# A transformer block with experts on one core: both pairs of logits of a tile of keys in one block, first loads from two queues, setup as a stream of its own

## The chip, the cores and the metric

The kernel runs on one core of a Trainium2 chip. The metric is the time of one execution on the device in microseconds (us), the median of several runs. A core has TensorE for matmuls (its matmul rows are called PE, its weight loads PEld), VectorE (DVE), ScalarE (ACT), GpSimd (POOL) and SyncE (SP, which here issues transfers), 16 DMA engines, SBUF with 128 partitions, and PSUM with 8 banks of 128x512 float32, into which TensorE writes.

## The reference

Input x is 8 batches of 512 positions with two signals of 64 channels. The output has 513 tokens of 128 channels for each batch.

```python
# tokens: four small attentions (8 channels), two to each signal
attn = lambda q, k, v: softmax(q @ k.T / sqrt(8)) @ v          # 512x512 logits
ecg_out = attn(ecg@w4, pcg@w5, pcg@w6) + alpha * attn(ecg@w1, ecg@w2, ecg@w3)
pcg_out = attn(pcg@w10, ecg@w11, ecg@w12) + gamma * attn(pcg@w7, pcg@w8, pcg@w9)
h = concat([cls_tok, concat([ecg_out, pcg_out], -1)], 1)       # 513 tokens x 128
# heads: 8 heads of 64, sigmoid instead of softmax, values are the normalised rows
n = layernorm(h); q = split(n@Wq) / 8; k = split(n@Wk)
h = h + sigmoid((q + rel_content_bias) @ k.T) @ split(n)
# experts: each token to its best 2 of 8, 128 -> 512 -> 128
n = layernorm(h); p = softmax(n@Wr + br); two largest of p are kept
h = h + sum over the two of p[e] * (relu(n@W1[e] + b1[e]) @ W2[e] + b2[e])
```

## The kernel before

The program is one list of steps, `PLAN`. Every engine walks this list from its start and does its own part of each step (TensorE the matmuls, ScalarE and VectorE what reads PSUM, GpSimd the indirect transfers, SyncE the loads), and waits on semaphores for the parts of others. So the order of `PLAN` is the order on every engine, and an engine that waits in a step holds back all its later steps.

`PLAN` is made by `plan()` from streams, which are texts of step names. A step is a kind, a number and a batch. The streams of a batch:

- `TOKENS`: `k`, `q`, `v` (projections), `max0..7` (logits of a query tile and two of the four attentions; VectorE takes the maximum, ScalarE sums the exponentials in `den`), `neg`, `shift` (the maxima go into the queries), `rcp`, `exp0..7` (logits of a tile of keys again, ScalarE exponentiates 128x1024 into `xe`), `av0..7` (these times the values, into the bank `Y`), `ot` (copy of that bank), `norm`, `ln1`, `xT`, `xp` (normalise and transpose).
- `PROJ`: `tk`, `tq`, and `qp`, `kp` (queries and keys of two heads, as a high and a low part).
- `HEADS`: `tanh0..15` (a pair of logits: two heads of one tile of 128 keys, six 64-row matmuls into two PSUM slots, then one tanh of 128x1024 by ScalarE into the ring `te`; sigmoid is worked out from tanh), `use0..7` (the four heads of one tile of keys times their values, four 128x32 matmuls into the bank `AC`), `at` (copy of that bank). `use i` reads what `tanh 2i` and `tanh 2i+1` left.
- `ROUTE`, `SCHED`: `mix` (adds the heads' output), layer norm, router, the two best experts, the place of each row, and the table of tiles of rows for each expert.
- experts: `ft`, `fu`, `fy` for each of 72 tiles of 128 rows (transpose, first and second layer). The weights of a tile (578 KB) and its rows come by loads that SyncE issues in steps `ldw` and `ldr`, after the `fy` of an earlier tile. After the last `use` the step `kept` issues seven loads of weights for the last experts.
- `CLASS`: the class tokens, and `setup0..5`: work done once, on the heads' weights and the class token (transposes of the weights, high and low parts, the constants that `tk` needs).

`weave()` (line 179) gives each step of a stream a due time: the stream's span in `SPANS` (in batches), shared out by the steps' lengths in `LENGTH` and `LONG`. It then takes, again and again, the step due first whose `needs()` are done. Lengths and spans are numbers that set the order, not durations. In the list before, setup's steps stand at fixed places in the first token stream, `FIRST_HALF`. `SHARE` says how many expert tiles are done by the end of each batch.

Six of PSUM's eight banks are a ring of slots, `W` (line 358), given out in the order of `PLAN` by `places()`: `max`, `exp` and `tanh` take two, most other steps one, and TensorE waits until the slot's last reader is through. `Y` and `AC` are the other two banks. Setup's results go through the bank `Y` (`S = Y`, line 369).

At the start SyncE issues `FIRST` (constants, `wqk`, `wv`), then the first `xin`, then ten smaller loads (`SMALL`) and the copies that lay out the experts' weights. TensorE's first `k` (line 1144), ScalarE (613) and VectorE (778) all wait for the whole of `FIRST`.

Names of matmul lines in the profile: L1147 `k`, L1151 `q`, L1154 `v`, L1163 `max`, L1168 `shift`, L1177 `exp`, L1228 `av`, L1183 `norm`, L1188 `xT`, L1129 to L1131 the triples of `tk`, `tq`, `qp`, `kp`, L1206 `tanh`, L1218 `use`, L1235 to L1237 `mix`, L1258 `ft`, L1266 `fu`, L1271 `fy`; setup is L1082 to L1107.

## Time and profile before

| | |
|---|---|
| median of 3 runs | 789.66 us (787.76 to 795.16) |
| profiled execution | 791.34 us |
| its span in the trace | 788.4 us |
| TensorE matmuls busy | 672.7 us, 85% of the span |
| weight loads busy | 411.7 us, 52% |
| ScalarE, VectorE busy | 451.1 us (57%), 388.1 us (49%) |
| GpSimd busy | 169.0 us (21%) |
| moved by DMA | 72.02 MB, 91 GB/s on the mean |

The span runs from the first instruction of the profile to its last. Matmuls overlap, so a row's length is longer than its distance to the next row's start. TensorE's granted clock is a share of full speed: 1.0 is the higher of its two levels, 2.4 GHz, 0.5 the lower, 1.2 GHz, and a value between is a mean over time.

### The profile page before, as it was taken

The page shows a single profiled execution, that of the slowest core. Times are in us where ns is not written, and L with a number is a line of the kernel's source. Part 1 is how long each engine was busy: PE and PEld are TensorE (multiplying, and loading weights), DVE is VectorE, ACT ScalarE, POOL GpSimd, SP SyncE. Part 2 cuts the span into 40 slices and gives each one's busy share as a digit, 9 for nine tenths or more (in the row PEclk, how much of TensorE's full clock was granted, in tenths as well). Part 3 has the DMA queues.
Part 4 walks back from the last instruction along what each step waited for, and adds up shares of the span by engine and source line. Part 5 has one row for each costly group of instructions (what it writes and reads, how often), then busy time and mean ns, then how long its engine had stood idle before and what let it go on. Part 6 is the DMA issues. An engine that isn't in the chain of part 4 may idle for free.

```text
span 788.4 us, 12669 instructions
## 1 busy us (share of the span) xinstructions
PE 672.7 (85%) x3950; PEld 411.7 (52%) x3950; DVE 388.1 (49%) x1187; ACT 451.1 (57%) x907; POOL 169.0 (21%) x202
## 2 busy tenths in 40 slices
PE   5785799889879989998999899989999997679850
PEld 3633433543534364456545654565467667678750
DVE  3515623751575376347634763476346634623325
ACT  1542785676487567745775577567755663225430
POOL 2000000004103000422041104110412443344330
PEclk9577699879979997999799979997999999769995
DMA  8500000000000601222032202220224458745948
GB/s 231 121 0 2 13 1 1 14 1 28 1 14 27 209 15 38 65 71 72 23 99 71 78 19 93 75 71 15 93 73 122 128 186 295 236 133 162 292 146 318
DMA packets 35759, 72.02 MB, mean 91 GB/s; under 512 B 7092, under 2 KB 18910, under 8 KB 35696
## 3 DMA queue, kind: packets, MB, share of 16 engines
q1 hardware_dynamic: 30112, 60.64, 25.6%
q0 software_dynamic: 4416, 8.48, 3.1%
q10 hardware_dynamic: 1168, 2.10, 0.7%
q8 instruction: 33, 0.54, 0.3%
q14 instruction: 30, 0.25, 0.1%
HBM read 60.03 MB, written 16.42 MB: 97 GB/s over the span
## 4 chain that ended last, share of the span: by engine, by line
PE 63%; issue 14%; DVE 9%; ACT 7%; DMA 3%; POOL 3%; SPq 1%; POOLq 0%; DVEq 0%; ACTq 0%
PE W L1206 12%; PE W L1266 8%; PE W L1271 7%; PE AC L1218 7%; PE Y L1228 5%; ACT W L635 4%; DVE nm L932 3%; PE W L1129 3%; PE W L1131 2%; PE W L1130 2%; POOL Xs L569 2%; PE W L1177 2%; PE W L1147 2%; PE W L1154 2%; PE W L1151 2%
## 5 line engine op out<-in xcount | busy, mean ns | idle before, releaser
L643 ACT ACTIVATE te<-W 128x1024 f32<-128x1024 f32 x128 | 131.5, 1031 | 47.6 <-PE W L1206 46.0
L1206 PE MATMUL W<-qk 64*128 64x512 f32 x768 | 132.6, 454 | 14.0 <-ACT W L635 12.2
L698 ACT ACTIVATE hs<-W,fw 128x128 f32<-128x128 f32 x260 | 74.4, 369 | 87.7 <-PE W L1266 85.9
L606 POOL DMA_INDIRECT Z<-ys,fr x72 | 72.0, 1000 | 231.6 <-DVE ys L1059 219.2
L1206 PEld LDWEIGHTS W<-qk 64*128 64x128 f32 x768 | 68.8, 200 | 53.2 <-issue 21.1
L635 ACT ACTIVATE W<-W,nm 128x512 f32<-128x512 f32 x128 | 84.8, 668 | 16.2 <-DVE nm L932 15.6
L1266 PE MATMUL W<-fx,fw 128*128 128x128 f32 x520 | 77.2, 295 | 15.6 <-issue 12.2
L629 ACT ACTIVATE xe<-W 128x1024 f32<-128x1024 f32 x64 | 65.1, 1030 | 34.4 <-PE W L1177 34.4
L932 DVE TENSOR_REDUCE nm<-W 128x2 f32<-128x1024 f32 x64 | 75.9, 1223 | 14.9 <-PE W L1163 13.9
L1266 PEld LDWEIGHTS W<-fx,fw 128*128 128x128 f32 x520 | 68.5, 204 | 27.2 <-issue 26.1
L569 POOL DMA_INDIRECT Xs<-rows,posu x64 | 61.6, 963 | 95.9 <-DVE posu L773 78.5
L1271 PE MATMUL W<-fw,hs 128*128 128x128 f32 x520 | 74.3, 289 | 2.5 <-ACT hs L698 1.1
L1218 PE MATMUL AC<-te,vz 128*32 128x512 f32 x512 | 74.3, 654 | 2.3 <-ACT te L643 2.3
L1271 PEld LDWEIGHTS W<-fw,hs 128*128 128x128 f32 x520 | 67.5, 202 | 10.6 <-issue 7.5
L539 POOL TENSOR_TENSOR sm<-sm,con 128x4 f32<-128x4 f32 x16 | 16.6, 1036 | 227.6 <-DVE sm L728 227.6
L1057 DVE TENSOR_TENSOR ys<-W,fw 128x128 f32<-128x128 f32 x65 | 18.9, 290 | 93.6 <-PE W L1271 90.8
L1228 PE MATMUL Y<-xe,v 128*64 128x512 f32 x256 | 64.2, 621 | 0.5 <-ACT xe L629 0.4
L1163 PE MATMUL W<-kz,qs 32*128 32x512 f32 x128 | 38.3, 643 | 21.1 <-ACT W L635 18.4
L957 DVE TENSOR_TENSOR x<-W,den 128x256 f32<-128x256 f32 x16 | 6.8, 424 | 77.9 <-PE W L1183 61.1
L1163 PEld LDWEIGHTS W<-kz,qs 32*128 32x128 f32 x128 | 15.5, 235 | 43.3 <-ACT W L635 30.4
L1050 DVE COPY fx<-W 128x128 f32<-128x128 f32 x72 | 20.6, 287 | 34.5 <-PE W L1258 33.8
L1177 PE MATMUL W<-qs,kz 32*128 32x512 f32 x128 | 29.7, 510 | 2.5 <-DVE cc L822 1.2
(237 smaller groups left out, 973.0 us busy)
## 6 DMA issues: line engine op xcount, KB each, us to landing
fw<-fwd SPq DMA_DIRECT2D x65, 578.0 KB, 4.4
fr<-Xs SPq DMA_DIRECT2D x72, 65.0 KB, 2.2
fwd<-in_w SPq DMA_DIRECT2D x2, 2048.0 KB, 15.1
qk<-Z SPq DMA_DIRECT2D x8, 512.0 KB, 7.8
...
Z<-ys,fr POOLq DMA_INDIRECT x72, 3.6
```

What stands on the lines that cost most here:

```text
L569: g.indirect_dma_start(Xs, bass.IndirectOffsetOnAxis(ap=posu[:, k, t:t + 1], axis=0), rows[:, k, t, :], None).then_inc(xs_done[n], 16)
L606: g.indirect_dma_start(Z, bass.IndirectOffsetOnAxis(ap=fr[:, i % RBUF, P:P + 1].bitcast(U32), axis=0), ys[:, i % YBUF, :], None, bounds_ch ...
L629: a.activation(xe[:, at:at + 2, :], W[:, slot(s):slot(s) + 2, :], ACT.Exp).then_inc(w_read[slot(s)], 1)
L635: ins = a.activation(W[:, slot(s, r), :], W[:, slot(s, r), :], ACT.Exp, bias=nm[:, t, c0:c0 + 1], accum_out=den[:, t, k, r:r + 1])
L643: a.activation(te[:, at:at + 2, :], W[:, slot(s):slot(s) + 2, :], ACT.Tanh, scale=0.5 * float(DK) ** -0.5).then_inc(w_read[slot(s)], 1)
L698: ins = a.activation(hs[:, i % 2, f, :], W[:, slot(s), tile(f)], ACT.Relu, bias=weights_of(i)[:, FW_B1 + f:FW_B1 + f + 1])
L932: v.tensor_reduce(nm[:, t, c0:c0 + ROWS + 1:ROWS], W[:, slot(s):slot(s) + 2, :], AX_X, ALU.max, negate=True).then_inc(max_ready, 1)
L1206: ins = mm(W[:, slot(s, r), :], kp[head, j, tile(t)], qp[head, j, :], start=part == 0, stop=part == 2)
L1218: ins = mm(AC[band, :], vz[:, n % 2, t, H // HALVES * k + j, :], te[:, (4 * group + j) % TRING, :], start=t == 0, stop=t == LT - 1)
L1228: ins = mm(Y[r * C:(r + 1) * C, :], v1[:, t * ATT + 2 * k + r, :], xe[:, (2 * pair + r) % XRING, :], start=t == 0, stop=t == LT - 1)
L1266: ins = mm(w[:, tile(f)], weights_of(i)[:, f * P:(f + 1) * P], fx[:, i % 2, :], start=True, stop=True)
L1271: ins = mm(w[:, 0:D], hs[:, i % 2, f, :], weights_of(i)[:, FW_W2 + f * P:FW_W2 + (f + 1) * P], start=f == 0, stop=f == FB - 1)
```

## The change

Five things are changed, and the arithmetic stays the same.

1. `HEADS` has the two pairs of a tile of keys next to each other (`tanh2 tanh3`), the `use` of the tile before them right behind (`use0`). The numbers in `LENGTH`, `LONG` and `SPANS` are others, so the weave is another in all batches.
2. `FIRST` no longer holds `wqk`. ScalarE's queue issues `wqk`, then the two loads of `FIRST`; SyncE starts with `xin`. `k` waits for `wqk` and `xin`, `v` for `FIRST`.
3. Setup is a stream, `SETUP`, with a span of its own. `needs()` puts `setup1` before `av0`, `setup2` before `norm0`, `setup5` before `tk0` of batch 0, and `setup0` after `v1`.
4. Setup's results from `setup1` on go through the bank of the heads (`S = AC`), only those of `setup0` through `Y`. `rcp` of batch 0 waits for the smaller loads.
5. `SHARE` ends with 37 instead of 36.

```diff
-FIRST_HALF = parse("""
-    k q v0 setup0 v1 max0 max1 max2 max3 setup1 max4 max5 max6 max7 setup2 neg shift setup3 rcp setup4 setup5
-""" + EXPS)
+SETUP = parse("setup0 setup1 setup2 setup3 setup4 setup5")
 HEADS = parse("""
-    tanh0 tanh1 tanh2 use0 tanh3 tanh4 use1 tanh5 tanh6 use2 tanh7 tanh8 use3 at0 tanh9 tanh10 use4 tanh11 tanh12 use5
-    tanh13 tanh14 use6 tanh15 use7 at1
+    tanh0 tanh1 tanh2 tanh3 use0 tanh4 tanh5 use1 tanh6 tanh7 use2 tanh8 tanh9 use3 at0 tanh10 tanh11 use4 tanh12 tanh13 use5
+    tanh14 tanh15 use6 use7 at1
 """)
...
-SPANS = {'proj': (-0.036, 0.519), 'heads': (0.205, 1.029), 'tokens': (0.055, 0.972), 'route': (1.06, 1.539), 'experts':
-         (-0.04, 1.114), 'class': (-0.658, -0.109), 'last route': (0.127, 0.363), 'last gap': (0.05, 0.556)}
-SHARE = [0, 5, 11, 17, 23, 36]
+SPANS = {'first': (-0.695, -0.22), 'setup': (-0.512, -0.064), 'proj': (-0.034, 0.518), 'heads': (0.205, 1.029), 'tokens':
+         (0.055, 0.972), 'route': (1.06, 1.552), 'experts': (-0.041, 1.12), 'class': (-0.756, -0.15), 'last route': (0.104,
+         0.38), 'last gap': (0.106, 0.517)}
+SHARE = [0, 5, 11, 17, 23, 37]
...
     if k == "tk":
-        return [("xp", 0, n)] + [("mix", 0, n - 2)] * (n > 1)
+        return [("xp", 0, n)] + [("mix", 0, n - 2)] * (n > 1) + [("setup", 5, 0)] * (n == 0)
+    if (k, i, n) == ("av", 0, 0):
+        return [("setup", 1, 0)]
+    if (k, i, n) == ("norm", 0, 0):
+        return [("setup", 2, 0)]
+    if (k, i) == ("setup", 0):
+        return [("v", 1, 0)]
...
-    streams = [([(k, i) for k, i in FIRST_HALF], 0, -0.6, 0.0)]
+    streams = [(TOKENS, 0, *span("first", 0)), (SETUP, 0, *span("setup", 0))]
...
-        S = Y
+        S, S0 = AC, Y
-        FIRST = ((con[:, 0:C_W], A["consts"][:, 0:C_W]), (wqk[:], A["wqk"]), (wv[:], A["wv"]))
+        FIRST = ((con[:, 0:C_W], A["consts"][:, 0:C_W]), (wv[:], A["wv"]))
...
         def _(sp):
-            for dst, src in FIRST:
-                sp.dma_start(dst, src).then_inc(first_in, 16)
             sp.dma_start(xin[:], A["xT"][0]).then_inc(xin_ready, 16)
...
         def _(act):
             a = nc.scalar
+            act.dma_start(wqk[:], A["wqk"]).then_inc(wqk_in, 16)
+            for dst, src in FIRST:
+                act.dma_start(dst, src).then_inc(first_in, 16)
             act.wait_ge(first_in, 16 * len(FIRST))
...
+            dve.wait_ge(wqk_in, 16)
+            v.tensor_scalar(wqk[:, 0:P], wqk[:, 0:P], float(DQ) ** -0.5, None, ALU.mult).then_inc(wq_ready, 1)
             dve.wait_ge(first_in, 16 * len(FIRST))
-            v.tensor_scalar(wqk[:, 0:P], wqk[:, 0:P], float(DQ) ** -0.5, None, ALU.mult).then_inc(wq_ready, 1)
...
                 elif kind == "rcp":
+                    if n == 0:
+                        dve.wait_ge(consts_in, 16 * len(SMALL))
...
                     if n == 0:
-                        pe.wait_ge(first_in, 16 * len(FIRST))
+                        pe.wait_ge(wqk_in, 16)
                     wait(pe, xin_ready, 16 * (n + 1))
...
                 elif kind == "v":
+                    if n == 0:
+                        pe.wait_ge(first_in, 16 * len(FIRST))
```

Of the numbers, `tanh` goes from 2.85 to 1.08, `use` from 3.3 to 8.0, `exp` stays at 2.32, `fy` goes from 4.2 to 1.9, `setup` from 0.74 to 3.15; `LONG` grows from 23 entries to 42. What they do is seen in the order. The first place is TensorE at the start, in batch 0's token steps, where line numbers of the change are 12 to 14 higher. Before:

```order
L1154 MATMUL W<-wv,xin 128x256 x2
L1082 MATMUL AC<-con,te 128x64 x8
L1085 MATMUL Y<-biasT,te 128x1 x8
...
L1163 MATMUL W<-kz,qs 128x512 x8
L1089 MATMUL Y<-con,hc 128x1
...
L1168 MATMUL W<-con,nm 128x128 x4
L1100 MATMUL Y<-kc,te 128x1 x8
L1102 MATMUL Y<-qc,te 128x1 x8
L1106 MATMUL Y<-cc,tq 128x1
L1107 MATMUL Y<-cc,tk 128x1
L1177 MATMUL W<-qs,kz 128x512 x6
```

Now:

```order
L1177 MATMUL W<-kz,qs 128x512 x16
L1182 MATMUL W<-con,nm 128x128 x4
L1094 MATMUL AC<-con,te 128x64 x8
L1097 MATMUL Y<-biasT,te 128x1 x8
L1191 MATMUL W<-qs,kz 128x512 x6
L1101 MATMUL AC<-con,hc 128x1
L1242 MATMUL Y<-xe,v 64x512 x4
...
L1197 MATMUL W<-con,ot 128x128 x8
L1112 MATMUL AC<-kc,te 128x1 x8
L1114 MATMUL AC<-qc,te 128x1 x8
L1202 MATMUL W<-con,x 128x128 x4
```

All sixteen matmuls of the maxima (now L1177) stand together, `setup0` (L1094, L1097) comes after the shift, `setup1` (L1101) after three `exp`, and `setup3` (L1112, L1114) between `norm` and `xT`. `setup2` stands just ahead of `norm`.

The second place is TensorE in batch 0's heads, around the maxima of batch 1. Before (L1206 is `tanh`, L1163 `max`, L1218 `use`, L1168 `shift`):

```order
L1206 MATMUL W<-qk 128x512 x6
L1163 MATMUL W<-kz,qs 128x512 x10
L1206 MATMUL W<-qk 128x512 x6
L1163 MATMUL W<-kz,qs 128x512 x6
L1206 MATMUL W<-qk 128x512 x6
L1218 MATMUL AC<-te,vz 32x512 x4
L1168 MATMUL W<-con,nm 128x128 x4
```

Now (L1220 is `tanh`, L1177 `max`, L1232 `use`, L1182 `shift`):

```order
L1220 MATMUL W<-qk 128x512 x12
L1177 MATMUL W<-kz,qs 128x512 x16
L1220 MATMUL W<-qk 128x512 x12
L1232 MATMUL AC<-te,vz 32x512 x4
L1182 MATMUL W<-con,nm 128x128 x4
```

The maxima are no longer parted by a pair of logits, and two pairs stand ahead of them and two behind. In batches 4 to 6 a `fu` stands between the last `max` and `tanh2` and an `fy` between `use0` and `shift`; in batch 3 a `fu` stands between `use0` and `shift`. The rest of the heads changes alike: twelve matmuls of `tanh`, then `use`.

The third place is SyncE's queue at the end of the last batch's heads, ahead of the seven loads of `kept` (L488, now L494). A TENSOR_LOAD reads a number of the schedule and carries the wait; `fw` are weights, `fr` rows; `sc_done k` comes when an earlier tile's output has been written, and there are eight of these. Before:

```order
L475 DMA fw<-fwd 128x1156
L460 TENSOR_LOAD sched [waits sc_done1]
L460 ISA x2
L461 ISA
L461 DMA fr<-Xs 128x130
L488 DMA qk<-fwd 128x1156 [waits w_ready]
L488 DMA qk<-fwd 128x1156 x6
```

Now:

```order
L481 DMA fw<-fwd 128x1156
L466 TENSOR_LOAD sched [waits sc_done0]
L466 ISA x2
L467 ISA
L467 DMA fr<-Xs 128x130
L494 DMA qk<-fwd 128x1156 [waits w_ready]
L494 DMA qk<-fwd 128x1156 x6
```

The wait ahead of the seven loads is that of tile 32 instead of 33, and the weights of tile 39, which stood ahead of them, now stand behind.

## Rows read from the trace of the kernel before

**Rows 1.** The page's chain that ended last: share of the span by engine.
```profile
PE 63%; issue 14%; DVE 9%; ACT 7%; DMA 3%; POOL 3%; SPq 1%; POOLq 0%; DVEq 0%; ACTq 0%
```

**Rows 2.** Stretches: busy us (count) of PE, PEld, DVE, ACT, POOL; PEclk, DMA, GB/s.
```profile
0.00:69.00 69.00, 43.87 (x191) 26.46 (x191) 26.33 (x66) 23.80 (x49) 5.72 (x14) 0.72 0.41 101
...
432.60:511.00 78.40, 74.26 (x432) 42.29 (x431) 43.53 (x133) 52.60 (x102) 17.29 (x20) 0.93 0.22 66
...
650.60:703.30 52.70, 36.77 (x267) 35.41 (x263) 23.50 (x106) 16.16 (x55) 23.34 (x26) 0.83 0.72 242
```

**Rows 3.** Timeline of the first loads: start, length, engine, line, [idle before, releaser].
```profile
2.14 0.43 SPq L440 DMA_DIRECT2D xin<-in_xT  x1
...
5.11 0.23 DVE L779 TENSOR_SCALAR wqk<-wqk 128x128 f32<-128x128 f32 x1 [5.11 <-DMA wv<-in_wv]
...
7.61 2.12 PE L1147 MATMUL W<-xin,wqk 128*128 128x512 f32 x2 [7.61 <-DMA xin<-in_xT]
```

**Rows 4.** The timeline of setup among batch 0's token steps.
```profile
13.57 1.90 PE L1085 MATMUL Y<-biasT,te 64*128 64x1 f32 x16
...
17.77 3.49 DVE L932 TENSOR_REDUCE nm<-W 128x2 f32<-128x1024 f32 x3
...
31.84 0.16 DVE L806 COPY kc<-Y 64x8 f32<-64x8 f32 x1 [2.28 <-PE Y L1095]
...
34.28 3.57 PE L1100 MATMUL Y<-kc,te 64*128 64x1 f32 x16
...
35.79 0.69 DVE L942 TENSOR_TENSOR qs<-qs,kk 128x512 fp32r<-128x512 f32 x1
...
37.72 3.55 PE L1102 MATMUL Y<-qc,te 64*128 64x1 f32 x16
...
44.05 1.65 PE L1177 MATMUL W<-qs,kz 32*128 32x512 f32 x6 [1.18 <-DVE cc L822]
```

**Rows 5.** The timeline of TensorE's two waits after batch 0's values.
```profile
58.72 1.07 PE L1183 MATMUL W<-con,ot 128*128 128x128 f32 x8 [0.78 <-ACT ot L649]
...
65.86 1.08 PE L1188 MATMUL W<-con,x 128*128 128x128 f32 x4 [6.07 <-DVE x L732]
```

**Rows 6.** TensorE's timeline: two pairs in a row, one beside an expert, an expert alone.
```profile
127.54 1.65 PE L1206 MATMUL W<-qk 64*128 64x512 f32 x12
...
641.68 0.96 PE L1206 MATMUL W<-qk 64*128 64x512 f32 x6
642.57 1.16 PE L1266 MATMUL W<-fx,fw 128*128 128x128 f32 x8
...
646.71 0.96 PE L1206 MATMUL W<-qk 64*128 64x512 f32 x6
...
660.28 1.06 PE L1266 MATMUL W<-fx,fw 128*128 128x128 f32 x8
```

**Rows 7.** TensorE's timeline around the maxima, and two groups of the page on ScalarE.
```profile
445.89 0.96 PE L1206 MATMUL W<-qk 64*128 64x512 f32 x6
...
462.45 1.50 PE L1168 MATMUL W<-con,nm 128*128 128x128 f32 x8
...
L643 ACT ACTIVATE te<-W 128x1024 f32<-128x1024 f32 x128 | 131.5, 1031 | 47.6 <-PE W L1206 46.0
...
L635 ACT ACTIVATE W<-W,nm 128x512 f32<-128x512 f32 x128 | 84.8, 668 | 16.2 <-DVE nm L932 15.6
```

**Rows 8.** Timelines of SyncE, TensorE and VectorE in the gap before the last experts.
```profile
656.43 4.46 SPq L488 DMA_DIRECT2D qk<-fwd  x7
...
689.71 8.33 SPq L482 DMA_DIRECT2D Xs<-blank  x8
...
672.27 2.04 PE L1266 MATMUL W<-fx,fw 128*128 128x128 f32 x8 [4.55 <-issue]
...
676.06 0.29 DVE L1057 TENSOR_TENSOR ys<-W,fw 128x128 f32<-128x128 f32 x1 [7.67 <-PE W L1271]
...
703.36 0.45 PE L1258 MATMUL W<-con,fr 128*128 128x128 f32 x1 [5.16 <-DMA fr<-Xs]
```

More of the change, by code:

```diff
@@ L129 @@
 CLASS = parse("cls0 clp0 cls1 cls2 clp2 cls3 clp3 cls4 cls5 clp5 cls6")
-LENGTH = {'k': 2.5, 'q': 2.0, 'v': 3.6, 'max': 0.56, 'neg': 2.5, 'shift': 5.5, 'rcp': 1.1, 'exp': 2.32, 'av': 1.04, 'ot':
-          0.0, 'norm': 3.0, 'ln1': 5.0, 'xT': 3.0, 'xp': 3.06, 'tk': 1.01, 'tq': 0.85, 'qp': 0.7, 'kp': 1.0, 'tanh': 2.85,
-          'use': 3.3, 'at': 0.0, 'mix': 1.55, 'mid': 3.0, 'lnb': 4.0, 'yT': 2.55, 'logits': 2.38, 'topa': 2.12, 'topb':
-          2.33, 'topc': 5.0, 'topd': 2.19, 'rank': 2.4, 'pos': 1.25, 'scha': 0.52, 'schb': 1.08, 'schc': 1.27, 'schd': 0.9,
-          'cls': 3.77, 'clp': 0.52, 'setup': 0.74, 'ft': 2.69, 'fu': 2.07, 'fy': 4.2}
@@ L141 @@
-SHARE = [0, 5, 11, 17, 23, 36]
+LENGTH = {'k': 2.5, 'q': 2.0, 'v': 3.6, 'max': 0.25, 'neg': 2.5, 'shift': 5.5, 'rcp': 0.33, 'exp': 2.32, 'av': 0.73, 'ot':
+          0.0, 'norm': 3.0, 'ln1': 5.0, 'xT': 3.0, 'xp': 3.06, 'tk': 0.82, 'tq': 0.82, 'qp': 0.59, 'kp': 1.05, 'tanh': 1.08,
+          'use': 8.0, 'at': 0.94, 'mix': 1.66, 'mid': 1.28, 'lnb': 5.6, 'yT': 2.55, 'logits': 2.72, 'topa': 1.96, 'topb':
+          2.18, 'topc': 6.2, 'topd': 5.02, 'rank': 1.1, 'pos': 2.54, 'scha': 0.19, 'schb': 1.0, 'schc': 1.92, 'schd': 0.92,
+          'cls': 11.78, 'clp': 1.4, 'setup': 3.15, 'ft': 2.69, 'fu': 2.07, 'fy': 1.9}
@@ new lines @@
+LONG = {('v', 1): 4.0, ('max', 7): 3.6, ('av', 0): 0.0, ('av', 2): 0.48, ('av', 4): 0.0, ('av', 6): 0.0, ('av', 7): 3.0,
+        ('tanh', 2): 0.0, ('tanh', 4): 0.0, ('tanh', 8): 0.0, ('tanh', 10): 0.1, ('tanh', 12): 0.0, ('tanh', 14): 0.0,
+        ('kp', 1): 3.4, ('v', 2): 6.32, ('v', 7): 1.36, ('exp', 0): 3.3, ('exp', 2): 0.86, ('tanh', 1): 6.0, ('qp', 4): 0.2,
+        ('qp', 1): 0.26, ('kp', 7): 14.62, ('v', 6): 3.46, ('kp', 6): 3.52, ('qp', 6): 6.08, ('kp', 5): 4.22, ('tanh', 0):
+        0.0, ('tanh', 3): 0.2, ('tanh', 5): 0.0, ('tanh', 6): 0.28, ('tanh', 7): 0.0, ('tanh', 9): 0.0, ('tanh', 11): 0.0,
+        ('tanh', 13): 0.0, ('tanh', 15): 0.0, ('use', 6): 3.5, ('av', 14): 5.9, ('av', 5): 0.8, ('max', 15): 2.15, ('qp',
+        15): 5.1, ('exp', 15): 2.2, ('v', 10): 0.0}
@@ L1084, in setup @@
                     for h in range(H):
-                        ins = mm(S[:, h:h + 1], wkT[:, h, :], biasT[0:DK, h:h + 1], start=True, stop=True)
+                        ins = mm(S0[:, h:h + 1], wkT[:, h, :], biasT[0:DK, h:h + 1], start=True, stop=True)
                     ins.then_inc(setup_pe, 1)
```

8 lines of the change are left out of this document (2 added, 6 removed).

## The prediction, made before the changed kernel ran

> **What bounds the kernel now.** I read the chain of work that ended last, then the busy time stretch by stretch, then the timeline of the stretches that the change touches. The chain [rows 1] is TensorE's for 63% of the span, and VectorE, ScalarE and DMA have 19% together: a change that lets TensorE get through its list sooner shows, one on another engine shows only where TensorE waits for it. The stretches [rows 2] tell where it waits. In the first 69.0 us, before any head of batch 0 can start, TensorE is busy 43.9 us and its granted clock is 0.72. In a middle batch (432.6 to 511.0) it is busy 74.3 of 78.4 us: only fewer or cheaper matmuls help there. In the gap after the last head (650.6 to 703.3) it is busy 36.8 of 52.7 us, and something else sets the length.
>
> The profiled execution took 791.34 us, 2.94 more than its span; the median of the runs is 789.66, so the sum below stands 1.7 us above it. I count no change in the 2.94.
>
> **First loads.** Before, xin is issued at 2.14, as the fourth on SyncE's queue, and the first matmul waits for it until 7.61; the three loads ahead of it were in at 5.11 [rows 3]. Now xin is first on SyncE and wqk first on ScalarE, and K needs these two only. Between a gain of nothing (all loads interleave) and 3.1 us (384 KB in by 4.5, which is later than the three loads' 582 KB suggest) I take 2.4. ScalarE's first activation follows K's matmul, so it comes earlier by about as much. The Trainium skill speaks against this part: "DMA: Bandwidth & Descriptors", section "Issuing engines are not separate DMA queues", says that transfers from several engines share the same 16 DMA engines and interleave, and only the time to issue is saved. By it the term would be 1.3 us (xin's issue moves by three issues, 0.43 us each in [rows 3]) and the sum 1.1 us higher. No row here has two queues loading at once; what the change also does, waiting for less, the rule does not touch.
>
> **Setup taken out of the first token steps.** TensorE's L1085, 1.90 us, stands between the two value matmuls and goes (1.9). From the first maximum's reduction at 17.77 to the end of setup2's wait at 31.84 there are 14.1 us; eight maxima at ScalarE's pace, two activations of 0.668 us each [rows 7], are 10.7: 3.4 go. The shifted queries are ready at 36.48 (35.79 + 0.69), but the first logits start at 44.05, behind 3.57 + 3.55 us of setup3 and what follows: 7.6 go [rows 4]. Together 12.9.
>
> It comes back in four places. setup1 now waits on TensorE, ahead of the first use of values, for VectorE's setup0, which stands behind the reciprocal: I take 1.9 us, the nearest row being L1085's, between 0 and 2.5. setup2 stands between the last values and norm0; VectorE waited 2.28 us for it [rows 4], and 0.78 us of the place is a wait for ScalarE already [rows 5]: 1.5 (0 to 2.8). setup3, 7.1 us at a granted clock that was low then, goes into TensorE's wait of 6.07 us for the normalised rows [rows 5]: 0.5 (0 to 1.1). setup4 and 5 now stand ahead of tk and cost what L1177 waited for them, 1.2 [rows 4]. Together 5.1. **Loads and setup: -2.4 - 12.9 + 5.1 = -10.2 us**, between -4 and -14.
>
> **Blocks of one tile shape.** I went through the order of both programs and counted how often two neighbouring TensorE steps differ in tile shape (64-row logits of the heads, 128x32 and 128x64 values, 32-row logits and maxima, full 128x128): 409 times before, 304 now. The 105 that go are 31 in batches 0 to 2, 55 in 3 to 6 and 19 in 7. The price is in [rows 6]: a pair of logits alone takes 0.89 us from its start (641.68) to the next step's (642.57), two pairs in a row are listed with 1.65 where one has 0.96, so the second costs 0.69: 0.20 less. An expert's first layer is listed with 1.16 alone and 1.06 in a run of full-size tiles, 0.10 less. I take 0.20 for each change that goes, at the higher clock: 21.0 us if all of it counted.
>
> It does not all count. In the stretch of the eight maxima, 445.89 to 462.45 [rows 7], TensorE waits for ScalarE anyway; two of the removed changes lie there in each of the seven batches that carry the next one's tokens: 2.8 us hidden. In batches 3 to 6 a tile's first layer now stands between the last maximum and the shift, at the lower of the two clocks: 2.04 us where it takes 1.06 elsewhere [rows 8, 6], 1.0 lost in each, 4.0. In batches 0 to 2 the values of heads no longer stand between the last values and norm0, so the 0.78 us wait for the copy returns [rows 5]: 2.3. **Blocks: -21.0 + 2.8 + 4.0 + 2.3 = -11.9 us**, between 0 and -18.
>
> **The gap.** SyncE issues seven loads of 578 KB for kept weights at 656.43. The load of the next tile's weights stands behind them, TensorE stops for 4.55 us before 672.27, and VectorE stands 7.67 us at that tile's second layer, with the last batch's routing queued behind it, until 676.06. After that the routing, the blanks (689.71) and the first row load (703.36) follow one another [rows 8]. In SyncE's new order one tile's loads fewer stand ahead of the seven, and the wait just before them is for a tile one earlier. A tile with its two logits and values takes 5.0 us there (641.68 to 646.71, [rows 6]), so the seven start that much earlier against the last use. The first layer that waits for weights behind them is now that of the tile before, and comes no sooner, so the stall of 4.55 mostly closes. I take 4.5, between 0 and 6.5. One tile's first layer more or less before the gap is work that only changes place. **Gap: -4.5 us.** From the first row load on, the order is the same.
>
> Sum: 791.3 - 10.2 - 11.9 - 4.5 = 764.7; I say 765.
>
> **Rivals.** *ScalarE takes the blocks back.* Two pairs in a row ask ScalarE for 2 x 1.031 us [rows 7] and TensorE is through in 1.58 (0.89 + 0.69); with three pairs of PSUM slots TensorE would wait for a free slot where it changed shape before. That takes the 11.9 away: 791.3 - 10.2 - 4.5 = 777 (773 to 781). For it: 0.48 us per block over 64 blocks is 31 us, more than the gain. Against: after each block come values or an expert tile that need no new slot. This is the Trainium skill's point in "TensorEngine Tiling (Array Packing)", section "Performance Considerations": tiling does not speed up the evacuation of PSUM; in this trace ScalarE is still the shorter one in the chain [rows 1].
>
> *Setup and gap give nothing.* The setup chain shows in full at tk and the routing finds another wait (the loads of kept weights land no earlier): 791.3 - 4 - 11.9 = 775 (771 to 780).
>
> *All three at their better ends:* 791.3 - 13 - 18 - 6.5 = 754 (749 to 758).
>
> *Slower: the clock falls sooner.* Ahead of the maxima both pairs are now done, so nothing of size interrupts eight maxima, and both next pairs, the values and the shift come after. If the granted clock drops earlier there and stays at the lower level through the work that follows, each microsecond of TensorE work at the higher level counts double. It decides from 26.6 / 7 = 3.8 us lost per batch with tokens; with 5 it is 764.7 + 35 = 800. For it: the first layer at 2.04 us after a wait [rows 8]. Against: middle batches keep 0.93 with that stretch in them [rows 2].
>
> *The change doesn't do what it says:* the count of shapes is not what costs time and the freed setup only uncovers the loads: no change, 789 (785 to 792).
>
> **Chances.** Forecast 0.54 (757 to 773), ScalarE 0.18, setup and gap 0.07, better ends 0.10, no change 0.06, slower 0.05. The likeliest time is 765. The range 752 to 781 holds the forecast, nearly all of the two cases at 775 and 777, and half of the better ends: 0.83. A measurement here can tell about 1%, 7.9 us. Faster by more than that, under 781.8: 0.54 + 0.18 + 0.07 + 0.10 less a little of the 777 case's upper edge, 0.88; within 1%: 0.07; slower: 0.05.
>
> **What would show it.** In the profile of the changed kernel: the first logits of batch 0's tokens (44.05 before) near 30, and the whole first stretch about 10 us shorter; the two pairs as rows of twelve matmuls, about 1.65 us listed, without idle time ahead of most of them; middle batches of about 76 us instead of 78.4; the stall of 4.55 us gone or short, and the blanks starting some 34 us after the last use of values instead of 39. I am wrong if rows of twelve matmuls carry waits for ScalarE, if the stretch of maxima grows by more than 3 us, or if VectorE stands at the class tokens' routing for the scatter of batch 6, which is queued nearer to it now.

## The result: 0.965 of the time before, and the profile after

The changed kernel takes 762.21 us (median of 4 runs, 759.72 to 765.99), the kernel before 789.16 beside it (median of 4): ratio 0.9649, 95% interval 0.9585 to 0.9712. In a later comparison on another chip it is 0.9676 (0.9649 to 0.9703). The profiled execution took 762.46 us with a span of 760.5, 28.9 us less than the profiled execution before; 26.6 had been predicted, and the medians are 27.0 apart.

The chain of waits, first. Against [rows 1] TensorE has 66% instead of 63, ScalarE 11 instead of 7, "issue" 8 instead of 14.

```profile
PE 66%; ACT 11%; issue 8%; DVE 7%; DMA 3%; POOL 3%; SPq 1%; POOLq 0%; ACTq 0%; DVEq 0%
```

Then the stretches: from, to, length, then busy time (count) of TensorE, its weight loads, VectorE, ScalarE and GpSimd, granted clock, DMA share, GB/s. Of the changed kernel: the first stretch, batches 0 to 6 together, batch 5 alone, batch 7, the gap.

```profile
0.00:56.52 56.52, 42.95 (x191) 26.72 (x191) 26.37 (x64) 23.52 (x49) 5.73 (x14) 0.71 0.46 123
...
56.52:568.94 512.42, 459.87 (x2631) 258.71 (x2631) 272.18 (x781) 342.76 (x625) 91.00 (x107) 0.91 0.16 47
...
412.33:490.58 78.25, 72.10 (x434) 43.62 (x432) 43.16 (x132) 52.14 (x101) 17.60 (x21) 0.91 0.22 67
568.94:628.43 59.49, 58.50 (x448) 43.60 (x446) 33.43 (x143) 37.65 (x83) 25.10 (x31) 1.00 0.52 158
628.40:677.16 48.76, 35.47 (x292) 33.88 (x288) 24.18 (x110) 17.57 (x61) 24.32 (x27) 0.95 0.82 274
```

Two stretches of the kernel before that [rows 2] does not have, batches 0 to 6 and batch 7:

```profile
69.00:585.89 516.89, 476.07 (x2631) 256.03 (x2631) 273.46 (x780) 344.90 (x628) 91.32 (x107) 0.92 0.16 47
...
585.89:650.64 64.75, 63.76 (x453) 44.32 (x453) 33.87 (x145) 38.75 (x80) 24.36 (x30) 0.97 0.47 144
```

The first stretch is 12.5 us shorter, batches 0 to 6 are 4.5 shorter, batch 7 is 5.3, the gap 4.0 (52.7 to 48.8), the experts behind it 1.7 (85.0 to 83.3), and 1.0 lies outside the span: 29.0, which is 28.9 but for rounding. The line to look at is that of batches 0 to 6. With as many matmuls, 2631 (one use more and one second layer less than before), TensorE is busy 16.2 us less and stands idle 11.7 us more (40.8 to 52.6): the matmuls did become cheaper, and of what they saved three quarters went into waits.

Which waits, the view of who waited for whom tells (engine, tile and line, releaser: total us, times, longest), over batches 0 to 6. Before:

```profile
PE W L1163 <- ACT W L635: 12.7, 19, 1.6
PE W L1206 <- ACT W L635: 12.2, 12, 1.6
...
PE W L1206 <- issue: 1.6, 4, 0.5
```

After:

```profile
PE W L1177 <- ACT W L644: 30.9, 35, 2.6
PE W L1220 <- issue: 4.7, 9, 0.7
...
PE W L1197 <- ACT ot L658: 3.1, 4, 0.8
PE W L1202 <- DVE x L741: 2.6, 3, 0.9
...
PE W L1220 <- ACT W L644: 2.0, 4, 0.5
```

Waits for ScalarE in the maxima and the pairs of logits among them go from 24.9 to 32.9 us. Waits for the copy of the values' bank ahead of `norm` (L1197) appear with 3.1, those for x ahead of `xT` (L1202) grow from 0.6 to 2.6, and unexplained ones in front of the logits grow by 3.1; the 2.3 us for `te` ahead of the uses go.

The stretch of maxima in batch 5, TensorE's timeline (start, length, line, tiles, [idle before, releaser]); it answers to [rows 7]:

```profile
428.44 1.67 PE L1220 MATMUL W<-qk 64*128 64x512 f32 x12
430.04 1.06 PE L1261 MATMUL W<-wr,yT 128*128 128x8 f32 x8
...
434.54 0.79 PE L1177 MATMUL W<-kz,qs 32*128 32x512 f32 x2 [2.38 <-ACT W L644]
...
441.14 2.07 PE L1280 MATMUL W<-fx,fw 128*128 128x128 f32 x8 [0.46 <-ACT W L644]
443.15 2.93 PE L1220 MATMUL W<-qk 64*128 64x512 f32 x12
...
448.28 1.06 PE L1182 MATMUL W<-con,nm 128*128 128x128 f32 x8
```

From the first logits to the shift it is 19.84 us instead of 16.56. One pair of logits and a first layer more lie in it, but no pair stands between the maxima; TensorE waits 2.38 us there and four times 0.55, and then works at the lower clock (granted clock 0.50 from 441.1 to 446.0): 2.07 for the first layer, 2.93 for two pairs that take 1.67 elsewhere.

The first stretch, TensorE, against [rows 3, 4, 5]:

```profile
4.18 2.12 PE L1159 MATMUL W<-xin,wqk 128*128 128x512 f32 x2 [4.18 <-DMA xin<-in_xT]
...
28.78 1.65 PE L1191 MATMUL W<-qs,kz 32*128 32x512 f32 x6
30.57 0.58 PE L1101 MATMUL AC<-con,hc 1*128 1x1 f32 x2
31.08 3.69 PE L1242 MATMUL Y<-xe,v 128*64 128x512 f32 x8
...
46.27 2.69 PE L1112 MATMUL AC<-kc,te 64*128 64x1 f32 x16
...
52.34 1.09 PE L1202 MATMUL W<-con,x 128*128 128x128 f32 x4
...
56.52 0.80 PE L1141 MATMUL W<-xh,rreph 128*128 128x512 f32 x1 [2.45 <-DVE cc L832]
```

The first logits (L1191) start 15.3 us earlier, the sum of the terms -2.4 and -12.9 to the tenth, though the first matmul starts 3.4 us earlier and not 2.4. From there to tk it is 27.7 us instead of 25.0: 2.8 came back where 5.1 had been counted. `setup1` costs 0.5 instead of 1.9, and `setup3` fills the old wait for the normalised rows exactly: `xT` starts without idle time.

The gap, SyncE and TensorE, against [rows 8]:

```profile
629.59 3.64 SPq L494 DMA_DIRECT2D qk<-fwd  x7
...
663.56 8.44 SPq L488 DMA_DIRECT2D Xs<-blank  x8
...
646.39 1.13 PE L1280 MATMUL W<-fx,fw 128*128 128x128 f32 x8 [1.72 <-issue]
...
677.16 0.45 PE L1272 MATMUL W<-con,fr 128*128 128x128 f32 x1 [4.59 <-DMA fr<-Xs]
```

The stall in front of a first layer is 1.72 instead of 4.55, and the blanks start 35.1 us after the last use (628.43) instead of 39.1. The prediction's third sign of error came too: VectorE stands 2.4 us at the class tokens' routing (L755, 614.83) for the scatter. It cost TensorE little, which is busy 58.5 of batch 7's 59.5 us.

### The profile page after: what moved, and what is told of

Read it like the earlier page. It is cut to its first block, busy times and chain, and to the rows that moved or that the text cites. A ratio compares the mean times of both kernels' runs of the same rounds, so it can differ in the third digit from the quotient of the medians.

```text
span 760.5 us, 12658 instructions
## 1 busy us (share of the span) xinstructions
PE 646.8 (85%) x3950; PEld 410.3 (54%) x3950; DVE 386.1 (51%) x1187; ACT 447.8 (59%) x907; POOL 169.4 (22%) x202
## 4 chain that ended last, share of the span: by engine, by line
PE 66%; ACT 11%; issue 8%; DVE 7%; DMA 3%; POOL 3%; SPq 1%; POOLq 0%; ACTq 0%; DVEq 0%
PE W L1220 12%; PE W L1280 9%; ACT W L644 8%; PE W L1285 8%; PE AC L1232 7%; PE Y L1242 6%; PE W L1141 3%; PE W L1143 2%; PE W L1142 2%; PE W L1191 2%; POOL Xs L575 2%; PE W L1159 2%; PE W L1168 2%; PE W L1163 2%; DVE nm L942 2%
## 5 line engine op out<-in xcount | busy, mean ns | idle before, releaser
L652 ACT ACTIVATE te<-W 128x1024 f32<-128x1024 f32 x128 | 125.6, 1029 | 36.6 <-PE W L1220 36.4
L1220 PE MATMUL W<-qk 64*128 64x512 f32 x768 | 119.0, 439 | 8.7 <-issue 5.3
L707 ACT ACTIVATE hs<-W,fw 128x128 f32<-128x128 f32 x260 | 74.4, 370 | 74.6 <-PE W L1280 74.5
L1220 PEld LDWEIGHTS W<-qk 64*128 64x128 f32 x768 | 73.1, 199 | 47.5 <-issue 21.1
L1280 PE MATMUL W<-fx,fw 128*128 128x128 f32 x520 | 75.4, 290 | 16.8 <-issue 9.9
L1280 PEld LDWEIGHTS W<-fx,fw 128*128 128x128 f32 x520 | 67.3, 200 | 34.5 <-issue 30.2
L1285 PE MATMUL W<-fw,hs 128*128 128x128 f32 x520 | 71.9, 282 | 1.0 <-ACT hs L707 1.0
L1285 PEld LDWEIGHTS W<-fw,hs 128*128 128x128 f32 x520 | 65.1, 195 | 13.7 <-issue 12.9
L1232 PE MATMUL AC<-te,vz 128*32 128x512 f32 x512 | 70.8, 626 | 2.0 <-ACT AT L663 2.0
L1177 PE MATMUL W<-kz,qs 32*128 32x512 f32 x128 | 40.3, 664 | 36.5 <-ACT W L644 35.2
L1242 PE MATMUL Y<-xe,v 128*64 128x512 f32 x256 | 66.5, 631 | 0.3 <-ACT xe L638 0.2
L545 POOL TENSOR_TENSOR sm<-sm,con 128x4 f32<-128x4 f32 x16 | 16.6, 1039 | 163.7 <-DVE sm L737 152.6
L1177 PEld LDWEIGHTS W<-kz,qs 32*128 32x128 f32 x128 | 16.8, 243 | 57.0 <-ACT W L644 52.4
L1005 DVE SCALAR_TENSOR_TENSOR qk<-W,bias,qk 128x512 fp32r<-128x512 f32 x32 | 23.9, 748 | 23.4 <-ACT qk L692 23.2
L1242 PEld LDWEIGHTS Y<-xe,v 128*64 128x64 f32 x256 | 14.9, 139 | 34.3 <-issue 19.9
```

What stands on the lines that cost most here:

```text
L652: a.activation(te[:, at:at + 2, :], W[:, slot(s):slot(s) + 2, :], ACT.Tanh, scale=0.5 * float(DK) ** -0.5).then_inc(w_read[slot(s)], 1)
L707: ins = a.activation(hs[:, i % 2, f, :], W[:, slot(s), tile(f)], ACT.Relu, bias=weights_of(i)[:, FW_B1 + f:FW_B1 + f + 1])
L1220: ins = mm(W[:, slot(s, r), :], kp[head, j, tile(t)], qp[head, j, :], start=part == 0, stop=part == 2)
L1232: ins = mm(AC[band, :], vz[:, n % 2, t, H // HALVES * k + j, :], te[:, (4 * group + j) % TRING, :], start=t == 0, stop=t == LT - 1)
L1242: ins = mm(Y[r * C:(r + 1) * C, :], v1[:, t * ATT + 2 * k + r, :], xe[:, (2 * pair + r) % XRING, :], start=t == 0, stop=t == LT - 1)
L1280: ins = mm(w[:, tile(f)], weights_of(i)[:, f * P:(f + 1) * P], fx[:, i % 2, :], start=True, stop=True)
```

## Experiments: the parts apart

My theory: the three terms add up. Its rivals: a part is given back by a neighbour, or ScalarE takes the blocks back. The first four kernels ran beside the kernel before at 786.2 us.

**The loads alone**, in the kernel before.

```diff
-SyncE:   consts, wqk, wv, xin, SMALL ...
+SyncE:   xin, SMALL ...        ScalarE: wqk, consts, wv
```

> The kernel before with one part of the change alone: the two weight matrices and the constants are issued from ScalarE's queue instead of SyncE's, ahead of everything; setup stays where it was. Theory A (the prediction's term for the loads): the first matmul starts near 4.5 us instead of 7.61 and most of it reaches the end, 2.4 us off, 786.8. Rival B (only the issue instructions are saved): first matmul near 6.3, 787.9. Rival C: the start moves, but setup's first step still stands behind its own small loads, so the end does not move: 789.2.

Measured: 785.25 us, ratio 0.9992 (0.9968 to 1.0015). The start moved by more than I had said, from 7.61 to 3.92, and tk by 3.0 (69.0 to 65.98), as TensorE's timeline and the stretches show:

```profile
3.92 2.11 PE L1149 MATMUL W<-xin,wqk 128*128 128x512 f32 x2 [3.92 <-DMA xin<-in_xT]
```

```profile
0.00:65.98 65.98, 43.01 (x191) 26.23 (x191) 26.30 (x66) 23.80 (x49) 5.72 (x14) 0.68 0.39 105
201.42:272.24 70.82, 63.88 (x330) 31.61 (x330) 39.12 (x115) 46.01 (x77) 11.30 (x14) 0.88 0.19 58
```

In this execution batch 2 is 2.5 us longer than before (68.36, at a clock of 0.93 instead of 0.88). So none of the three theories had it whole: the gain is there at 65.98, and at the end no more than 2.5 of it can be, by the interval; Rival C's time, no change, fits as well as a gain of 2.4. The Trainium skill's rule in "DMA: Bandwidth & Descriptors", section "Issuing engines are not separate DMA queues", that only the time to issue is saved, would have made the start 1.3 us earlier by the estimate in the prediction. The measured 3.7 is more, but the first matmul now also waits for two loads and not for four; no run parts the two, so the rule is neither borne out nor refuted here.

**The first stretch alone**: the changed kernel's list up to tk of batch 0, the kernel before's from there.

```diff
-PLAN = plan()
+PLAN = changed[:tk0] + before[tk0:]
```

> The first stretch of the changed kernel (loads from two queues, setup as a stream in the heads' bank) followed by the order of the kernel before from the first step after it on: blocks, kept weights and tail as before. Theory A (parts add up): the first step of the tanh projections starts 12.5 us earlier, as in the changed kernel, and all of it reaches the end: 776.7. The prediction's own term: 10.2 off, 779.0. Rival B (a later stretch gives part of it back, by the clock or by the loads of the experts' weights): 781 to 785.

Measured: 774.36 us, ratio 0.9837 (0.9801 to 0.9872), by it 12.8 us off (10.1 to 15.6); tk at 56.58, 12.4 earlier. Theory A, with no sign that a later stretch gave it back; by the time alone the prediction's 10.2 is just inside the interval.

**The reverse**, the old first stretch with the new order behind it.

```diff
-PLAN = plan()
+PLAN = before[:tk0] + changed[tk0:]
```

> The reverse: the kernel before with its own first stretch, followed by the changed kernel's order from there on (pairs of logits in one block, experts' steps and kept weights as in the change). Theory A (the prediction's terms: blocks -11.9, gap -4.5): 16.4 off, 772.8. Rival B (105 fewer changes of tile shape pay in full with nothing given back): 21 + 4.5 off, 763.7. Rival C (ScalarE paces the maxima and takes the blocks back, only the gap and the last batch pay): about 8 off, 781.

Measured: 773.53 us, ratio 0.9825 (0.9789 to 0.9862), by it 13.8 us off (10.8 to 16.6): between A and C, nearer to A, which lies just inside the interval; B and C lie outside. The two halves multiply to 0.9665; both together are 0.965 to 0.968. The parts add up.

**The kept loads alone**, one pair of loads earlier in the kernel before.

```diff
-... ldw39 ldr41 use7 kept fu35 ...
+... kept ldw39 ldr41 use7 fu35 ...
```

> The kernel before with one edit: the seven loads of the kept weights stand one pair of loads (one of weights, one of rows) earlier on SyncE's queue. Theory A (the prediction's term for the gap): the wait of 4.55 us in front of the first expert layer behind these loads mostly goes and the time falls by 3 to 4.5 us, 785 to 786. Rival B (the wait is only moved to the next row load, as the queue carries the same bytes): 789.2, no change. Rival C (the loads collide with the last heads' expert weights): 1 to 3 us slower.

Measured: 788.17 us, ratio 1.0024 (0.9997 to 1.0051): no gain. By the ratio it is 1.9 us slower, between 0.2 faster and 4.0 slower, so Rival B and Rival C are not told apart. TensorE's stall came one tile earlier, with the routing of the last batch still behind it, and SyncE's blanks start 39.0 us after the last use (649.77), as before:

```profile
665.25 2.04 PE L1348 MATMUL W<-fx,fw 128*128 128x128 f32 x8 [3.79 <-issue]
...
688.76 8.39 SPq L564 DMA_DIRECT2D Xs<-blank  x8
```

And the kernel with only the first stretch changed, whose order in the gap is the old one, issues the seven loads 4.0 us after its last use (636.70), not 5.8 as in the profile of before, and its gap is 49.9 us, not 52.7:

```profile
640.66 4.22 SPq L576 DMA_DIRECT2D qk<-fwd  x7
```

With the loads alone it is 3.9 and 49.7. In the ten executions with the new order in the gap, the changed kernel, the reverse and the variants below, the gap is 46.4 to 49.7 us, 48.7 in the middle. So some 2.9 of the 4.0 us were that one profiled execution of before, in which the row load ahead of the seven came late, and the new order is worth about 1.1. It does so with 25 matmuls more in the gap (292 against 267): one second layer came from batch 7, and tile 48's first and tile 47's second layer from behind the gap.

## Experiments: where the blocks' gain went

The kernel before stood at 785.4 to 785.7 us beside these; the changed kernel, measured again, is what they are compared with, by the ratios where they ran on another chip. In their edits `max`, `neg`, `shift`, `av`, `ot` and `norm` are the next batch's steps, the others the running batch's, in batches 0 to 6 unless other ones are named.

> The changed kernel itself, unedited, on the chip on which its three variants run, so that they can be compared with it. 0.965 of the kernel before, with batches 0 to 6 as long as in the kernel before (to 0.5 us, but for a stretch at another clock), batch 7 shorter by 4.8 to 5.3 us.

Measured: 760.14 us, 0.9676 (0.9649 to 0.9703). Batches 0 to 6 take 511.4 us, 458.4 of them busy; with the old order behind the new first stretch it was 515.5 and 475.1. The same picture: 16.7 us less work, 4.1 less time. Against the profile of before, batches 1, 3 and 4 are 1.2 to 2.1 us shorter, more than the 0.5 I had expected; batch 7 is 5.3 shorter.

Of the 4.5 us in the result, 3.6 lie in batch 3 (78.2 to 74.6 us), which takes 76.2 us here and 77.5 in the reverse. Over all executions, four with the old order in batches 0 to 6 and three with the new, these batches take 515.5 to 517.7 us and 511.4 to 514.0, on the mean 4.0 apart; TensorE is busy 475.1 to 477.2 and 458.4 to 461.4. So the picture does not hang on that one batch.

**The second pair between the maxima again.**

```diff
-tanh0 tanh1 max0 max1 max2 max3 max4       max5 max6 max7 tanh2 tanh3 use0 neg shift
+tanh0       max0 max1 max2 max3 max4 tanh1 max5 max6 max7 tanh2 tanh3 use0 neg shift
```

> The changed kernel with one edit: in batches 0 to 6 the second pair of logits stands between the fifth and the sixth step of maxima again, where the kernel before had it, instead of beside the first pair. It costs two changes of tile shape more in each batch, 14 in all, 2.8 us at 0.20. Theory A (the block is paid for by the maxima, which now stand together and wait 4.6 us a batch for ScalarE instead of 1.4 to 2.2): the waits fall by 1.5 to 2.5 us a batch and the sum is 8 to 14 us faster than the changed kernel. Theory B (ScalarE's 16 evictions of 0.66 us set the stretch whatever stands between them, and the pair is only moved): 0 to 3 us slower than the changed kernel.

Measured: 764.17 us, 0.9727 (0.9704 to 0.9751), 4.0 us slower than the changed kernel: Theory B, a little beyond its range. The stretch of batches 0 to 6, and the waits in it:

```profile
56.19:571.79 515.60, 464.50 (x2630) 261.16 (x2631) 271.29 (x781) 342.86 (x625) 90.94 (x107) 0.91 0.15 46
PE W L1260 <- ACT W L727: 22.4, 21, 2.6
PE W L1303 <- ACT W L727: 7.7, 11, 1.4
```

30.1 us instead of 33.4: part of the waits went, part followed the pair. Theory A had set 4.6 us a batch against the 1.4 to 2.2 at the maxima alone; with the waits at the pair's own logits, which stood among the maxima, they had been 3.6 a batch before, so about 1 could be won and not 1.5 to 2.5. And TensorE is busy 6.1 us more than the changed kernel's 458.4, more than 14 changes at 0.20 cost: between the maxima the pair takes 1.65 us for six matmuls (439.12 in batch 5, granted clock 0.50), as it did before the change.

**The first use and the second block among the maxima.**

```diff
-... max0 max1 max2      max3 max4 max5             max6 max7 tanh2 tanh3 use0 neg shift
+... max0 max1 max2 use0 max3 max4 max5 tanh2 tanh3 max6 max7                  neg shift
```

> The changed kernel with two moves in batches 0 to 6: the first use of a pair (it writes no slot of the ring) goes from behind the last maxima to behind the third step of maxima, and the second block of two pairs of logits to behind the sixth. Four changes of tile shape more in each batch. Theory A (TensorE's waits for ScalarE in the maxima are the loss, and work without a slot fills them): 1 to 1.5 us a batch for the use, as much again for the block: 7 to 15 us faster than the changed kernel. Theory B (the waits are only moved, the changes cost 0.8 a batch): 0 to 6 us slower.

Measured: 763.16 us, 0.9704 (0.9674 to 0.9734), 3.0 slower: Theory B. The waits for ScalarE in the maxima and the block among them fell from 33.4 to 21.0 us, and 11.2 appeared at the shift, which now waits for VectorE's numbers:

```profile
56.92:573.73 516.81, 468.73 (x2631) 268.71 (x2631) 271.91 (x781) 342.80 (x625) 90.89 (x107) 0.90 0.15 46
PE W L1260 <- ACT W L727: 16.2, 20, 1.6
PE W L1265 <- DVE nm L1029: 11.2, 5, 3.9
PE W L1303 <- ACT W L727: 4.8, 7, 1.8
```

Batches 1 and 2 grew by 2.8 and 2.9 us, 5 and 6 shrank by 1.4 and 1.0. TensorE is busy 10.3 us more than the changed kernel's 458.4. Changes of shape are not the reason: behind the last maxima two fall away, so in the order there are two more in each of batches 0 to 3 and one in 4 to 6, 11 in all, and not four in each. Half of it is the shift, right behind the maxima now: its matmuls take 13.0 us in all instead of 7.7.

**The maxima two by two behind four blocks.**

```diff
-tanh0 tanh1 max0 ... max7 tanh2 tanh3 use0 neg shift ... tanh4 tanh5 use1 ...
+tanh0 tanh1 max0 max1 use0 tanh2 tanh3 max2 max3 use1 ... tanh6 tanh7 max6 max7 use3 neg shift
```

> The changed kernel with the maxima of the next batch set two by two behind each of the first four blocks of logits, each block followed by its use, in batches 0 to 6; the other four blocks are set evenly behind the shift. ScalarE's load per block and two maxima is 2.04 + 2.68 = 4.7 us, TensorE's 1.65 + 1.3 + 0.93 + 0.6 (three changes) = 4.5. Theory A (the loss is that ScalarE's work of the maxima stands in one place): the waits of 5 us a batch go, nothing waits instead: 20 to 30 us faster than the changed kernel. Theory B (the shift comes later and the exponentials behind it, now without logits beside them, wait for ScalarE instead): within 5 us of the changed kernel. Theory C (TensorE's work alone sets the batch, waits are filled by a lower clock anyway): no change to 2 us slower.

Measured: 817.76 us, 1.0403 (1.0374 to 1.0431). All three expectations failed, by 50 us and more. I had added up ScalarE's load and overlooked its order: each `use` needs the tanh of its pair, which now stands in ScalarE's queue behind the two maxima of the block before.

```profile
PE AC L1314 <- ACT te L734: 36.9, 36, 1.6
```

36.9 us of waits for `te` (2.3 in the kernel before) and a shift that comes later make batches 0 to 6 longer by 3.7 to 12 us each. The run says nothing on whether a spread with the uses one block later would pay.

**The shift ahead of the second block.**

```diff
-max7 tanh2 tanh3 use0 neg shift
+max7 use0 neg shift tanh2 tanh3
```

> The changed kernel with one move in batches 0 to 6: the shift of the next batch's tokens stands ahead of the second block of logits instead of behind it (the first use stays ahead of the shift and covers the wait for its numbers). No change of tile shape more. In the changed kernel the shift's numbers are ready at 80.7 us in batch 0 and TensorE comes to it at 84.2, behind a block of 2.99 us at the lower clock. Theory A (the chain of the next batch's tokens, which the block holds up there, sets the length of batches 0 to 2): 2 to 3 us a batch shorter there, up to 2 in batches 3 to 6: 6 to 15 us faster than the changed kernel, 0.949 to 0.960 of the kernel before. Theory B (TensorE's own work sets every batch; the order around the shift only moves waits): within 2 us of the changed kernel, 0.965 to 0.970.

Measured: 762.62 us, 0.9711 (0.9697 to 0.9726): by the ratio 2.7 us slower than the changed kernel, with intervals that overlap: no gain, Theory B or somewhat worse. Batches 0 and 1 are 64.3 and 68.7 us, batch 2 is 69.9. TensorE reached the shift at 79.9 instead of 84.2, counted from tk 3.1 us sooner, and came to the next tk 0.5 sooner. The tokens' chain alone does not set these batches. The edit does put in a change of shape, one a batch. And in batch 0 the use, the shift and the block take 5.9 us together where they took 5.4: right behind the maxima TensorE works at the lower clock (granted clock 0.50 from 78.0 to 82.0), which now falls on the use and the shift, 1.94 and 2.08 us instead of 1.62 and 1.16.

**A change of tile shape, put in.** The output stays the same; one small matmul of 128 rows in the middle of each block.

```diff
 elif kind == "tanh":
+    if i % 2:
+        mm(W[:, slot(s), 0:DK], kh[0:P, j, tile(t)], qh[0:P, j, 0:DK], start=True, stop=True)
     for part, (kp, qp) in enumerate(...):
```

> The changed kernel with one matmul more in the middle of each block of two pairs of logits, 64 in all: 128 rows by 128 columns of weights, 64 columns moved, its result overwritten by the block's next matmul. It puts two changes of tile shape into each block. The output stays the same. Theory A (a change costs 0.17 to 0.20 us; TensorE sets the length of batches 3 to 7 and the tokens' chain that of batches 0 to 2): the block grows by 0.4 to 0.5 us, 3.5 to 4 us a batch, which show in full in batches 3 to 7 and by less than half in 0 to 2: 18 to 24 us slower than the changed kernel. Theory B (TensorE sets every batch): 28 to 32 slower. Theory C (a change of tile shape costs next to nothing, what the block saves is something else): 64 x 0.05 to 0.1, 3 to 6 slower.

Measured: 781.39 us, 0.9954 (0.9937 to 0.9971), 21.8 us slower than the changed kernel: Theory A's time, but not its distribution. Every batch grows by 2.2 to 3.3 us, batches 1 and 2 by 2.5 and 2.9. TensorE's timeline in batch 0:

```profile
93.73 0.96 PE L1222 MATMUL W<-qk 64*128 64x512 f32 x6 [0.40 <-DVE qk L1005]
94.62 0.30 PE L1218 MATMUL W<-qk 128*128 128x64 f32 x1
94.85 0.96 PE L1222 MATMUL W<-qk 64*128 64x512 f32 x6
95.75 1.06 PE L1234 MATMUL AC<-te,vz 128*32 128x512 f32 x8
```

The parted block takes 2.02 us from its start to the next step's, the whole one 1.60 (428.44 to 430.04 in the stretch of maxima above). That is 0.42 for two changes and one matmul of 64 columns; what that matmul would cost in its neighbours' shape was not measured, so 0.21 a change is the upper end. The waits for ScalarE in the maxima are 31.9 us, as without it. So the blocks are on the path in every batch, 0 to 2 too, and the waits stand beside them, not in their place. Of the 22.4 us that TensorE is busy longer in batches 0 to 6 (480.8 against 458.4), 19.3 show in their length. Work put into the blocks counts almost in full; so what took the gain is more likely the other moves of the new order than that cheaper blocks count for little. No run has the blocks with all other steps in their old places.

**The moves that helped, in the batches where they helped.** First the use and the second block among the maxima in batches 3 to 6 alone:

> The run with the first use and the second block among the maxima, now in batches 3 to 6 alone (with experts' layers beside the heads). That run had batches 1 and 2 longer by 2.8 and 2.9 us and batches 5 and 6 shorter by 1.4 and 1.0 than the changed kernel beside it. Theory A (batches 0 to 2 are set by the tokens' chain, which the block among the maxima holds up; from 3 on by TensorE): 1 to 4 us faster than the changed kernel, 0.962 to 0.966. Theory B (the differences between batches were those of single runs): the same as the changed kernel, 0.967.

Measured: 758.09 us, 0.9660 (0.9640 to 0.9679); the interval takes in the changed kernel's 0.9676, so A and B are not told apart by the time. By batch, 5 and 6 are 76.5 and 76.9 us, 1.2 to 1.3 shorter than in the changed kernel measured again, as in the run with the moves in all batches (76.5 and 77.2); 3 and 4 are not clearly so.

Then, with it, the end of the tokens in batches 0 to 2:

```diff
-... tanh10 tanh11 use4 av6 av7      ot1 norm ... use7 xp    tk
+... tanh10 tanh11      av6 av7 use4 ot1 norm ... use7 xp k' tk
```

(`k'` is the first matmul of the batch after next.)

> The changed kernel with the moves of the run before in batches 3 to 6 (first use and second block among the maxima), and in batches 0 to 2 two small moves to the end of the next batch's tokens, where the changed kernel waits 0.8 us for the output's copy, 0.9 for x and 1.1 for xl: the fifth use goes behind the last product with the values, and the first matmul of the batch after next (k, 0.9 us) ahead of the first step of the tanh projections. Theory A (in batches 0 to 2 the blocks' gain is lost in these waits at the end of the serial chain, for want of small work between them): 1 to 2 us a batch shorter than the changed kernel (64.8 to 65.7, 69.1 to 69.4, 68.2 to 68.3), with the moves in batches 3 to 6 some 4 to 7 us faster than the changed kernel, 0.959 to 0.963 of the kernel before. Theory B (the waits only move to the next step of the chain): batches 0 to 2 as in the changed kernel, 0.966.

Measured: 755.66 us, 0.9614 (0.9593 to 0.9635), Theory A's range; its interval lies below the changed kernel's and below that of the run before it; the middles are 0.6% and 0.5% apart. TensorE's timeline at the end of batch 1 shows `use4` in the place of the wait for the copy and `k'` in that for xl:

```profile
178.37 1.07 PE L1315 MATMUL AC<-te,vz 128*32 128x512 f32 x8
179.37 1.09 PE L1280 MATMUL W<-con,ot 128*128 128x128 f32 x8
...
188.09 2.05 PE L1242 MATMUL W<-xin,wqk 128*128 128x512 f32 x2
189.29 1.08 PE L1224 MATMUL W<-xh,rreph 128*128 128x512 f32 x1
```

The wait for the copy falls from 3.1 us to 0.8 in batches 0 to 6, that for xl from 3.1 to none that is listed. Batches 0 and 1 are 63.9 and 68.3 us (64.8 to 65.7 and 68.9 to 69.4 in three executions of the changed order), batch 2 is 68.5 and did not shrink: half of A's mechanism. It is the fastest of the kernels run.

## Why the prediction was right, and where it was not

**Loads and setup, -10.2: right, 12.5 measured, 12.8 alone.** The 15.3 us up to the first logits came out to the tenth by luck: the loads gave 3.4 there and not 2.4, the setup taken out 11.8 and not 12.9. Of the 5.1 given back only 2.8 were. `setup1` was priced by the nearest row, 1.9 us, and cost 0.5. That the loads by themselves are worth 2.4 at the end is not shown: alone they gave 0.6, with an interval from a gain of 2.5 to a loss of 1.2.

**The price of a change of shape, 0.20: right.** In batches 0 to 6 there are 86 changes fewer and TensorE is busy 16.2 to 16.7 us less, 0.19 each; one matmul and two changes put in cost 0.42. In batch 7 there are 19 fewer, and it is 5.3 us shorter, of which 1.0 is one use that left it for batch 6.

**"It does not all count": the mis-sized step.** I took off 2.8 for what is hidden in the maxima, 4.0 for the lower clock and 2.3 for the copy; 8.1 us were to remain in batches 0 to 6, and 4.5 did. The work is not where it failed: by my terms TensorE was to be busy 13.2 us less, and it is 16.2. The first layers of the experts' tiles (L1266, now L1280) do cost 2.9 us more, 25.6 to 28.5, but the shifts (L1168, now L1182) cost 2.8 less, 10.6 to 7.8. What failed is the waits: I had counted 5.1 us more of them, and there are 11.7. The maxima took 8.0 in waits for ScalarE, not 2.8, and in batch 5 their stretch grew by 3.3 us, past the 3 that I had named as a sign of error, though part of that is work moved into it. The copy's wait came back, 3.1, and beside it the wait for x grew by 2.0, which I had not named. So middle batches are 77.8 to 78.4 us and not 76; my own terms give 77.1 (55 changes in four batches are 2.75 us a batch, less 0.4 and 1.0), so the 76 did not follow from the sum.

Rival 1, ScalarE takes the blocks back, is true in batches 0 to 6 for about half, 8.0 of 16.2 us, only not at the blocks themselves, whose rows of twelve carry 2.0 us of waits for ScalarE in all: at the maxima. The rule of the Trainium skill beside that rival, in "TensorEngine Tiling (Array Packing)", section "Performance Considerations", that tiling does not speed up the evacuation of PSUM, agrees with the trace there: 16 evictions of 0.65 to 0.74 us stand back to back on ScalarE.

Why the waits grew there is shown in part. The pair of logits was not all that left the maxima. Before, the router's logits stood among them in batches 2 to 6, and in 3 to 6 a layer of an expert's tile too, as TensorE's timeline of batch 5 shows:

```profile
448.02 1.16 PE L1271 MATMUL W<-fw,hs 128*128 128x128 f32 x8 [0.19 <-ACT te L643]
449.01 0.96 PE L1247 MATMUL W<-wr,yT 128*128 128x8 f32 x8
```

Now the router's logits come ahead of the maxima (L1261 at 430.04 in the stretch above) and a layer behind them (L1280 at 441.14). My account of the second place of the change does not name this, and the prediction did not count it. In batches 0 and 1, where of these steps only the pair left the maxima, the waits for ScalarE grew by 1.3 us (7.8 to 9.1), in batches 2 to 6 by 6.6 (17.2 to 23.8); with the pair put back they are 8.8 and 21.4. So most of the growth goes with the other steps that left. That they caused it is argued: no run puts them back alone.

**The gap, -4.5: right in number (4.0), wrong in cause.** The loads moved earlier gave nothing alone; the stall that they cause then stands ahead of the routing's transposes, while in the changed kernel, as before, the waiting layer stands behind the router's logits. That this is the reason is argued. And nearly three quarters of the difference was the profiled execution before, whose seven loads were held 5.8 us and not 4.0 behind the last use.

The three errors, 2.3 more, 2.2 less and 0.5 less, and 2.7 us behind the gap and outside the span that I had set at nothing, add to 2.3 us of 790. The time was right partly because they offset each other, which is luck. Of the 2.7, the 1.7 behind the gap goes with the order, which is not the same from the first row load on: tile 48's first and tile 47's second layer stand ahead of that load now, and 399 matmuls follow it instead of 415. What stands behind takes 83.0 to 85.5 us in four executions of the old order and 81.2 to 83.5 in ten of the new.

**Open.** Whether the blocks would keep more of the 16 us if the router's logits and the experts' layers stayed among the maxima; why batch 2 does not shrink with the last moves; and whether the loads reach the end.
